# Writing p_hi by a second exp from the score bank instead of a copy of p

**Trace summary.** One profiled execution on the slowest core, in us unless ns is written; L12 is line 12 of the kernel. 1 busy time (PEld: TensorE's weight loads), 2 busy tenths in 40 slices (PEclk: granted clock), 3 DMA queues, 4 the chain that ended last, 5 costly groups with the idle time before them and its releaser, 6 DMA issues.

```text
span 644.6 us, 21271 instructions
## 1 busy us (share of the span) xinstructions
PE 596.4 (93%) x7312; PEld 425.7 (66%) x7312; DVE 567.4 (88%) x1821; ACT 542.3 (84%) x1043; POOL 455.8 (71%) x522
## 2 busy tenths in 40 slices
PE   2468999999999999999999999999999999999774
PEld 1125677777767777777767777777777777777552
DVE  5787999899989999899989999899989999889732
ACT  3338899889998899889998899889998899889871
POOL 4004698758877598668877598768877598768882
PEclk9769999999999999999999999999999999999998
DMA  9442333444334343433344343434344343433100
GB/s 263 103 98 51 89 80 87 96 100 100 78 91 100 82 100 87 100 95 95 83 96 100 81 100 86 100 79 105 84 100 101 76 101 92 100 92 92 36 1 17
DMA packets 67595, 58.27 MB, mean 90 GB/s; under 512 B 8608, under 2 KB 67104, under 8 KB 67488
## 3 DMA queue, kind: packets, MB, share of 16 engines
q1 hardware_dynamic: 67488, 56.91, 36.8%
HBM read 4.32 MB, written 2.10 MB: 10 GB/s over the span
## 4 chain that ended last, share of the span: by engine, by line
PE 66%; POOL 10%; issue 8%; ACT 8%; SPq 3%; DVE 3%; DMA 0%; POOLq 0%; ACTq 0%; DVEq 0%
PE job L721 22%; PE score L721 19%; PE y L721 13%; PE approx L721 8%; POOL p_lo L398 5%; PE job L756 3%; POOL fg L413 3%; ACT fr L492 2%; ACT p_hi L483 2%; POOL ft L410 2%; ACT p L476 2%; SPq L293 2%; SPq L309 1%; DVE approx L628 1%; PE approx L796 1%
## 5 line engine op out<-in xcount | busy, mean ns | idle before, releaser
L398 POOL TENSOR_TENSOR p_lo<-p,p_hi 128x512 f16<-128x512 f32 x256 | 305.8, 1199 | 123.5 <-ACT p_hi L483 122.8
L628 DVE CUSTOM_DVE_ANT_0 approx<-approx,maskb 128x512 f32<-128x512 f32 (+3 forms) x512 | 242.6, 506 | 21.3 <-PE approx L721 20.9
L476 ACT ACTIVATE p<-score 128x512 f32<-128x512 f32 x320 | 195.2, 610 | 47.9 <-PE score L721 46.2
L721 PE MATMUL score<-stack 128*128 128x512 f16 (+7 forms) x1024 | 221.4, 300 | 0.5 <-ACT p L476 0.4
L483 ACT ACTIVATE p_hi<-p 128x512 f16<-128x512 f32 x320 | 206.0, 644 | 1.7
L721 PE MATMUL y<-v_hi,p_hi 128*128 128x65 f16 x1280 | 149.3, 194 | 9.4 <-POOL p_lo L398 6.9
L721 PE MATMUL y<-v_lo,p_hi 128*128 128x64 f16 x1280 | 149.6, 193 | 0.0
L721 PE MATMUL y<-v_hi,p_lo 128*128 128x65 f16 x1280 | 149.5, 193 | 0.0
L721 PEld LDWEIGHTS y<-v_hi,p_hi 128*128 128x128 f16 x1280 | 120.4, 97 | 30.9 <-POOL p_lo L398 13.0
L721 PE MATMUL approx<-stack 128*128 128x512 f16 (+3 forms) x512 | 122.9, 303 | 9.3 <-DMA stack<-qk 5.5
L721 PEld LDWEIGHTS y<-v_lo,p_hi 128*128 128x128 f16 x1280 | 118.5, 98 | 8.6
(11 more groups left out here) (78 smaller groups left out, 945.0 us busy)
## 6 DMA issues: line engine op xcount, KB each, us to landing
stack<-qk SPq DMA_DIRECT2D x384, 128.0 KB, 2.4
xs<-x_dram SPq DMA_DIRECT2D x8, 256.0 KB, 5.5
out_dram<-res SPq DMA_DIRECT2D x8, 256.0 KB, 2.6
stack<-mrow SPq DMA_DIRECT2D x64, 2.0 KB
w_raw<-wqT_dram SPq DMA_DIRECT2D x1, 512.0 KB, 4.0
w_raw<-wkT_dram SPq DMA_DIRECT2D x1, 512.0 KB, 6.5
w_raw<-wvT_dram SPq DMA_DIRECT2D x1, 512.0 KB, 6.9
w_raw<-wo_dram SPq DMA_DIRECT2D x1, 512.0 KB, 8.7
```

The costliest lines, as they stand in the source:

```text
L398: pool.tensor_tensor(p_lo[:, p % 2, s], p32[:, p % 2, s], p_hi[:, p % 2, s], ALU.subtract).then_inc(p_lo_pool, 1)
L476: nc.scalar.activation(p32[:, p % 2, c * 512:(c + 1) * 512], score_bank[(CH * p + c) % 2][:, :], ACT.Exp, scale=SCALE).then_inc(exp_done, 1)
L628: last = V.tensor_tensor_reduce(src[:, at:at + w], src[:, at:at + w], maskb[:, T - w:T], 1.0, LOWEST, ALU.add, ALU.max, mx[:, b, h * TT + ...
L721: return nc.tensor.matmul(o, l, r, start=start, stop=stop)
```

**Starting point.**

| | before |
|---|---|
| time, median of 3 runs | 647.99 us (645.93 to 648.04) |
| time of the profiled execution | 646.37 us |
| its span in the trace | 644.6 us |
| TensorE (PE) busy | 596.4 us, 93% |
| VectorE (DVE) busy | 567.4 us, 88% |
| ScalarE (ACT) busy | 542.3 us, 84% |
| GpSimd (POOL) busy | 455.8 us, 71% |
| exp to p, L476 | 320 instructions, mean 610 ns |
| copy to p_hi, L483 | 320 instructions, mean 644 ns |
| p_lo on GpSimd, L398 | 256 instructions, mean 1199 ns |
| relu to fr, L492 | 128 instructions, mean 614 ns |

**Computes.**

```python
xn = _layernorm(x, axis=-1)
x = x + attn(xn, w_q, w_k, w_v, w_o) + ffn(xn, Win, bin_, W1, b1, W2, b2, Wout, bout)

# attn
q = jnp.einsum('ntc,hdc->nhtd', x, w_q)      # k and v alike
a = jnp.einsum('nhtd,nhsd->nhts', q, k) * scale
a = jnp.where(causal[None, None, :, :], -jnp.inf, a)
a = jax.nn.softmax(a, axis=3)
y = jnp.einsum('nhts,nhsd->nthd', a, v).reshape(n, t, -1)
return y @ w_o

# ffn
s = jnp.einsum('btd,dm->btm', x, Win) + bin_
h = jax.nn.relu(s[..., None] * W1 + b1)
g = jnp.einsum('btmh,mh->btm', h, W2) + b2
out = jnp.einsum('btm,md->btd', g, Wout) + bout
```

**Change tried.** p_hi is no longer a copy of p32 made in the next place. It is a second exp of the same scores, read from the PSUM bank and written as f16, directly behind the exp that writes p32 and ahead of the jobs and relus of that place. The semaphore exp_done, for which TensorE waits before it writes the bank again, is raised by the second exp, and the makers of p_lo wait for it too; p_hi_done is gone. The values are the same.

```diff
--- before.py
+++ after.py
@@ -248,7 +248,6 @@
         mrow_done = sem("mrow_done")
         score_done = sem("score_done")
         exp_done = sem("exp_done")
-        p_hi_done = sem("p_hi_done")
         p_lo_done = sem("p_lo_done")
         p_lo_pool = sem("p_lo_pool")
         pv_done = sem("pv_done")
@@ -393,7 +392,7 @@
 
             def p_low(g, p, c):
                 s = slice(c * 512, (c + 1) * 512)
-                pool.wait_ge(p_hi_done, CH * g + c + 1)
+                pool.wait_ge(exp_done, CH * g + c + 1)
                 pool.sem_inc(pool_on, 1)
                 pool.tensor_tensor(p_lo[:, p % 2, s], p32[:, p % 2, s], p_hi[:, p % 2, s], ALU.subtract).then_inc(p_lo_pool, 1)
 
@@ -474,15 +473,11 @@
                 if positive(g - 1):
                     act.wait_ge(*low_there(g - 2, c))
                 nc.scalar.activation(p32[:, p % 2, c * 512:(c + 1) * 512], score_bank[(CH * p + c) % 2][:, :],
-                                     ACT.Exp, scale=SCALE).then_inc(exp_done, 1)
-
-            def p_high(g, p, c):
-                act.wait_ge(exp_done, CH * g + c + 1)
+                                     ACT.Exp, scale=SCALE)
                 if positive(g - 1):
                     act.wait_ge(pv_done, 2 * (g - 1))
-                nc.scalar.activation(p_hi[:, p % 2, c * 512:(c + 1) * 512], p32[:, p % 2, c * 512:(c + 1) * 512],
-                                     ACT.Copy).then_inc(p_hi_done, 1)
-
+                nc.scalar.activation(p_hi[:, p % 2, c * 512:(c + 1) * 512], score_bank[(CH * p + c) % 2][:, :],
+                                     ACT.Exp, scale=SCALE).then_inc(exp_done, 1)
 
             def hidden(n, u, s_read):
                 if s_read is not None:
@@ -511,11 +506,8 @@
                     if job[:2] == ("V", 1):
                         for c in range(2):
                             exp(0, 0, c)
-                        p_high(0, 0, 0)
                 for c in range(2, CH):
                     exp(0, 0, c)
-                    p_high(0, 0, c - 1)
-                p_high(0, 0, CH - 1)
 
             def body(n, first, last):
                 table = numbered(n, first, last)
@@ -524,16 +516,12 @@
                     g, p = PAIRS * n + slot + 1, slot + 1
                     run = not (last and p >= PAIRS)
                     for c in range(CH):
-                        if run and c >= 1:
-                            p_high(g, p, c - 1)
                         if run:
                             exp(g, p, c)
                         for job in table[slot, c]:
                             high(n, *job)
                         for u in ffn_at(slot, c):
                             hidden(n, u, at["F", 0] + 1 if u == 0 else None)
-                    if run:
-                        p_high(g, p, CH - 1)
 
             def epilogue():
                 for job in numbered_epilogue():
@@ -640,7 +628,7 @@
 
             def p_low(g, p, c):
                 s = slice(c * 512, (c + 1) * 512)
-                dve.wait_ge(p_hi_done, CH * g + c + 1)
+                dve.wait_ge(exp_done, CH * g + c + 1)
                 V.tensor_tensor(p_lo[:, p % 2, s], p32[:, p % 2, s], p_hi[:, p % 2, s], ALU.subtract).then_inc(p_lo_done, 1)
 
             def y_norm(g, p, h):
```

**Estimate beforehand.** TensorE was taken to set the pace in the middle, hiding the change there; in the last batch a loop through the relu and GpSimd's p_lo adds 1.5 us. Sum: 648.0 + 1.5 = 649.5 us, range 645 to 654.

**Effect.** The edit cost 1.4% of the run time.

The changed kernel takes 656.57 us (median of 4 runs, 653.66 to 656.82) against 646.96 us before (4 runs, 644.55 to 648.04) on the same chip: 1.014 times as long, 95% interval 1.0103 to 1.0178. The forecast was 649.5 us, with a range that ended at 654. The profiled execution of after took 656.45 us, its span is 654.6 us, 10.0 us longer than that of before (644.6 us).

The account below looks back on a forecast made before the run.

Parts of the forecast that it names:

- TensorE sets the pace in the middle: Between 40 and 600 us TensorE is busy 551.26 of 560 us, so at most some 8.7 us of gaps to win.
- In the middle it stays hidden: In the middle the relu loop would take 8.42 + 0.5 = 8.92 us, under the 9.34 us TensorE needs per slot.
- A saving on ScalarE offsets the later release of banks: In the middle, where ScalarE is full, some 0.1 us saved in a few places of a slot offsets later bank release.
- The way to a clearly slower kernel: Shorter and three-relu slots: later relu reaches TensorE, about 0.8 us per batch in seven batches, ending at 655 us; slower: 0.31.
- In the last batch the earlier p_hi buys nothing: Last batch, from about 600 us: p_hi about a microsecond earlier gains nothing, as the 8.42 us loop runs through the relu.
- The last batch, +1.5 us: Last batch: the exp put ahead of the relu lengthens the 8.42 us loop by 0.5 us, three times: +1.5 us.
- The bank of scores held for two exps: Score banks are free about 0.5 us later; in the middle a ScalarE saving offsets this.
- The two exps follow one another without a wait: On ScalarE two independent instructions start about 0.5 us apart; not waiting for the predecessor's end saves some 0.1 us in places.

**Why the prediction was wrong.**

A slot is the work on one pair of heads, eight to a batch. In it p_hi is the f16 rounding of the exps and p_lo the rest, made in five chunks: chunk 0 by VectorE, chunks 1 to 4 by GpSimd. The forecast was 649.5 us (645 to 654), and 656.57 us were measured.

**The main cause.** Of the 10.0 us between the two profiled executions, 6.4 us lie in the seven batches of the middle, and they come from VectorE's p_lo (chunk 0), which stands still while GpSimd makes its own p_lo. With p_hi earlier (0.6 us for chunk 1 in slot 2, the third of a batch) and the relus later (0.45 us for what stands behind them on GpSimd), GpSimd no longer pauses between the p_lo of chunk 4 and that of chunk 1, and that pause was where VectorE's p_lo used to fit. In slot 2 it grew from 0.69 to 1.63 us and the slot from 8.51 to 9.38 us. What shows it: with this one instruction changed so that it reads one tensor from SBUF and one from PSUM (it then leaves out the subtraction of p_hi), and nothing moved, it took 0.69 us even beside GpSimd's p_lo, the seven batches fell from 514.65 to 508.4 us (before: 508.2), and the kernel took 648.83 us, 1.0034 times before in place of 1.014. The changed operation is not the reason: the same kind of subtraction as before, into yT, with one input in PSUM, took 0.68 or 0.69 us in all 64 cases of the changed kernel. With GpSimd's chunk 1 held back until VectorE's p_lo was done, p_lo took 0.69 us in slot 2 and the slot 8.50 us; in slots 3 and 4 the two still met (1.51 and 1.58 us), and that kernel took 654.36 us.

**"TensorE sets the pace in the middle", read from 551 busy of 560 us: the step that failed.** From it the prediction put the cost in the middle at nothing; it was 6.4 us. The busy share was right and the conclusion was not. VectorE was busy 522 of the same 560 us, and in slots 3 and 4 it already set the length: there a slot is its p_lo plus 7.74 us, before and after. In slot 2 it was within some 0.1 us of doing so (8.51 us with a p_lo of 0.69 us). With 1.02 us of other work put on VectorE in slot 2 of the kernel before, and nothing moved, slot 2 went from 8.51 to 9.31 us. TensorE's short waits for a bank of q, k, v and yT products, 11 of up to 0.9 us, are where it reached the end. A busy TensorE only says that its own work is nearly as long as that of the engine it follows; the slack had to be read slot by slot, on every engine. I had taken one slot of 9.34 us for all.

**"In the middle it stays hidden".** I had followed the later relu from engine to engine as a wait, and as a wait it costs little there: the kernel with one SBUF input has the later relu as well, and its seven batches took 508.4 us. That bound is loose, for the undisturbed p_lo of that kernel also gains what the kernel before lost to it in slots 3 and 4. What was not asked is beside what GpSimd's work would now run. The later relu pushes one p_lo, and the earlier p_hi pulls the next, onto an instruction of VectorE that reads SBUF twice. The trace of before had this contention in plain sight: the same instruction took 0.69 us in most slots and 1.2 us in others, and its mean was 844 ns.

**"A saving on ScalarE offsets the later release of banks".** The saving came, and bought nothing: from 40 to 600 us ScalarE was busy 20 us less, and from 80 to 600 us it waited 55.3 us for TensorE's scores, where it had waited 39.6 us.

**The way to a clearly slower kernel: near in number, wrong in path.** It gave 655 us, from a later relu that reaches TensorE, 0.8 us in each of seven batches. The seven batches did take 0.9 us more each on average, but by VectorE's p_lo: with one input of that in PSUM and the relus as late, 6.2 of the 6.4 us went. That the sum came out so near is luck.

**"In the last batch the earlier p_hi buys nothing".** Right there, where the chain runs over the relu; in the middle the earlier p_hi closed one side of GpSimd's gap.

**The last batch, +1.5 us.** The mechanism was right. The relu comes 0.48 us later behind its exp, GpSimd waits 1.40 us for it, not 0.91 us, and TensorE waits for the p_lo at the end of that chain. The term was too small: the period went from 8.42 to 9.11 us, not 8.92 us, and the stretch from 79.85 to 82.10 us, +2.3 us. It had counted three periods of +0.5 us; two came, +1.3 us in all, and +0.9 us lie ahead of and behind them. The rest of a period is the same contention, this time with GpSimd as the one that stands: one of its instructions took 0.30 us too long in a period of before (1.02, not 0.72 us) and one takes 0.50 us too long after (0.98, not 0.48 us). In the kernel with one SBUF input the period in which VectorE's p_lo still had the old form was 9.11 us, with 0.98 us again, and the one with the new form 8.61 us: 8.42 - 0.30 + 0.49. There p_lo also began later, behind GpSimd's instruction, so that this pair does not tell the form from the moment.

**The bank of scores held for two exps.** It costs the middle nothing, as forecast. With the second exp put a place later, where the bank is held longer still, a middle batch took 72.7 us, as before. That kernel took 653.62 us; in its profiled execution, 5.4 us longer than before, 4.4 us lay in the start-up, where the first scores follow one another with nothing between, 0.2 us in the middle and 0.9 us at the end. In the start-up the held bank costs the changed kernel something too, as the next part but one shows.

**The two exps follow one another without a wait.** Right: 0.48 us from start to start. It matters more than I said. With the copy in that place instead, which must wait for its exp, it was 0.62 us, and the kernel took 667.53 us.

**The start, +1.3 us: put at nothing, and open in part.** The granted clock is at the lower of its two levels (1.2 and 2.4 GHz) from 42 to 46 us in both kernels (0.51 and 0.50 of full speed, TensorE busy 3.35 and 3.31 of 4 us). In the kernel before it is at the upper level from 46 us, in the one after it rises only near 48 us. After and then before, stretches:

```profile
46.00:48.00 2.00, 2.00 (x6) 0.55 (x4) 1.09 (x4) 1.97 (x4) 0.00 (x0) 0.54 0.80 189
```

```profile
46.00:48.00 2.00, 1.36 (x8) 0.46 (x6) 1.92 (x5) 1.97 (x4) 0.00 (x0) 1.00 0.79 184
```

Some 0.8 of the 1.3 us stand there: VectorE's first read of the approximate scores comes at 47.80 us, not 46.95 us. Whether the change itself delays the rise is open: over the same 2 us the granted clock was 0.58 and 0.87 in the two other kernels with the change and 0.95 to 1.00 in the four without it. The remaining 0.5 us are TensorE's waits for a score bank, which it now gets only after the second exp. Before, and then after:

```profile
54.87 0.38 PE L721 MATMUL score<-stack 128*128 128x512 f16 x1 [0.36 <-ACT p L476]
```

```profile
55.12 0.28 PE L709 MATMUL score<-stack 128*128 128x256 f16 x1 [0.62 <-ACT p_hi L479]
56.18 0.38 PE L709 MATMUL score<-stack 128*128 128x512 f16 x1 [0.34 <-ACT p_hi L479]
```

From one mrow (the small VectorE instruction that opens a slot) to the next, ahead of slot 0 of the first batch, the three kernels with the change took 18.2 us and those that free the bank with the first exp 17.0 to 17.6 us.

**What to carry to other kernels.**

Before an input is made available earlier, ask which engine will start earlier by it and what it will run beside. A pause of an idle engine can be the gap in which another engine's instruction runs undisturbed, and it closes from both sides when one input comes earlier and another later. Where VectorE and GpSimd share elementwise work, look at the spread of one instruction's duration, not at its mean: the form that took 0.69 us in one place and 1.6 us in another was being held up, and giving it one operand from PSUM took it out of the contention.

**What the runs showed of the hardware.**

- A VectorE tensor_tensor with both inputs in SBUF (128x512, f16 from f32 and f16) takes 0.69 us alone. Begun while GpSimd's tensor_tensor runs, it ends 0.55 us after GpSimd does (1.63 us in one kernel, and 1.51 us with 0.56 us in another). It goes the other way too: GpSimd's p_lo took 1.69 us, not 1.16 us, where VectorE's began 0.01 us ahead of it and took 0.69 us, and GpSimd's tensor_scalar took 0.98 us, not 0.48 us, where a p_lo of VectorE ran. With one input in PSUM VectorE's instruction took 0.69 us in 60 of 60 cases and GpSimd's beside it 2.28 us for two, and a tensor_tensor with one input in PSUM 0.68 or 0.69 us in 64 of 64. By the Trainium skill, "SBUF — State Buffer", section "Who interferes with whom", a VectorE instruction with two SBUF inputs contends with a GpSimd instruction that reads SBUF, the later one blocks until the other ends, and one with a single SBUF input, outside the 2-port modes, does not contend. The traces agree, with 0.69 us and 1.63 us for the same work; only in the case of the tensor_scalar the one that stood has the earlier start in the trace, by 0.02 us.
- VectorE's reciprocal of 900 columns took 5770 ns and of 430 columns 2834 ns, 6.2 ns a column more, where other VectorE instructions of 512 columns began 0.60 us apart. With an estimate from the latter I was six times too low.
- ScalarE starts an independent activation of 128x512 about 0.48 us after the last one, though each lasts 0.6 us, and one that reads the result of the last one 0.62 us after it.
